# Second token tile turned by DMA instead of TensorE in the preparation, and the third tile's centring moved behind the first gate

### What does this kernel compute?

```python
xn = layernorm(x)
# recurrent branch s, low rank (8 and 32)
n  = layernorm(xn) * gamma + beta
h  = scan(n @ W_in + b_in, sigmoid(decay_logit))          # along the tokens
a  = xn + h @ W_out + b_out + n * D_skip
s  = a + relu((layernorm(a) * gamma + beta) @ W_down + b_down) @ W_up + b_up
# quantized branch, 8 bits, one scale per token and per column of the 2048 x 2048 kernel
y  = relu(fake_quant(xn) @ fake_quant(kernel) + fake_quant(bias))
out = x + s * silu(fake_quant(y))
```

### Which lines change?

The turns of z1 and i1 on TensorE leave the preparation. Tile 1's z is turned by DMA as soon as GpSimd has it; its integers are made by ScalarE behind the seeds of tile 0, brought to bf16 by GpSimd, and turned by DMA. Tile 1's statistics move behind the last column maximum (k15) and its load behind all column loads; the large constants are loaded ahead of k12. In the first pass of the loop tile 2 is centred behind the gate of tile 0, its absolute maximum stands behind the gated product, and its integers behind the four additions of tile 0. Later passes keep their order.

```diff
...
         by_pool = (4, 7, 10, 13)
-        turns = ["k0", "k1", "k2", "i0", "k3", "k4", "z0", "k5", "k6", "k7", "k8", "k9", "k10", "k11", "k12", "k13", "z1", "k14",
-                 "i1", "k15"]
+        turns = ["k0", "k1", "k2", "i0", "k3", "k4", "z0", "k5", "k6", "k7", "k8", "k9", "k10", "k11", "k12", "k13", "k14",
+                 "k15"]
         def turn(m):
             kind, n = turns[m][0], int(turns[m][1:])
...
                     out = kq3[:, 8 * h:8 * h + 8, 128 * n:128 * (n + 1)]
                 else:
                     out = (zT if kind == "z" else ixT)[n][:, 1024 * h:1024 * (h + 1)].rearrange("p (j f) -> p j f", f=128)
-                done = (f"T_{turns[m]}_{h}", "wup2" if turns[m] in ("z1", "i1") else None)
                 if engine is V:
-                    V.put(lambda e, out=out, src=src: e.tensor_single_scalar(out, src, -MAGIC, OP.add), *done,
+                    V.put(lambda e, out=out, src=src: e.tensor_single_scalar(out, src, -MAGIC, OP.add), f"T_{turns[m]}_{h}",
                           mark=f"C_{turns[m]}_{h}")
                 elif kind == "z":
                     S.put(lambda e, out=out, src=src: e.activation(out, src.bitcast(BF16), AF.Identity, bias=0.0, scale=1.0),
-                          *done, mark=f"C_{turns[m]}_{h}")
+                          f"T_{turns[m]}_{h}", mark=f"C_{turns[m]}_{h}")
                 else:
-                    S.put(lambda e, out=out, src=src: e.activation(out, src, AF.Identity, bias=cm1536[:], scale=1.0), *done,
+                    S.put(lambda e, out=out, src=src: e.activation(out, src, AF.Identity, bias=cm1536[:], scale=1.0), f"T_{turns[m]}_{h}",
                           "cm1536", mark=f"C_{turns[m]}_{h}")
         def k_rows(q):
...
         def v_wg():
             V.put(lambda e: e.tensor_copy(wg[:, 0:33], pu[0:9, 0:33]), "wg_mm", mark="wg")
-        def p_px_init():
-
-            for q in range(4):
+        def p_px_init(banks):
+
+            for q in banks:
                 P.put(lambda e, q=q: e.matmul(px[:, 512 * q:512 * (q + 1)], onesb[:], kq[:, 0:512], start=True, stop=True,
-                                              skip_group_check=True), f"C_i1_{q}" if q < 2 else f"C_k15_{q - 2}",
+                                              skip_group_check=True), f"C_k14_{q}" if q < 2 else f"C_k15_{q - 2}",
                       mark=f"px_init{q}")
...
         def g_z(c):
             _, ln = cell(c)
             G.put(lambda e: e.tensor_scalar(z_t, xc_t[c % 2][:], ln[:, 1:2], ln[:, 5:6], OP.mult, OP.mult),
-                  f"xc{c}", f"T_z{c - 1}_1" if 1 <= c <= 2 else f"zT{c - 1}" if c else None, prev=True, mark=f"z{c}")
+                  f"xc{c}", f"T_z{c - 1}_1" if c == 1 else f"zT{c - 1}" if c else None, prev=True, mark=f"z{c}")
         def turn_z(c):
             Y.dma(lambda e: e.dma_start_transpose(zT[c % 2].rearrange("p (j t) -> p j t", t=CH), z_t),
-                  d_z[c % 2], f"z{c}", f"p1_{c - 2}" if c >= 2 else None, mark=f"zT{c}")
+                  d_z[c % 2], f"z{c}", (f"p1_{c - 2}" if NB < 4 else f"pu{c - 2}") if c >= 2 else "wup2", mark=f"zT{c}")
         def s_center(c):
             st, _ = cell(c)
...
         def s_quant_x(c):
             st, _ = cell(c)
             S.put(lambda e: e.activation(ix16, xc_t[c % 2][:], AF.Identity, bias=c1536[:], scale=st[:, 4:5]),
-                  f"inv{c}", f"T_i{c - 1}_1" if 1 <= c <= 2 else f"ixT{c - 1}" if c else "c1536", mark=f"ix16_{c}")
+                  f"inv{c}", f"T_i{c - 1}_1" if c == 1 else f"ixT{c - 1}" if c else "c1536", mark=f"ix16_{c}")
         def g_ixb(c):
             G.put(lambda e: e.tensor_scalar(ixb, ix16, -MAGIC, 1.0, OP.add, OP.mult), f"ix16_{c}", mark=f"ixb{c}")
             Y.dma(lambda e: e.dma_start_transpose(ixT[c % 2].rearrange("p (j t) -> p j t", t=CH), ixb),
-                  d_i[c % 2], f"ixb{c}", f"y{c - 2}_3" if c >= 2 else None, mark=f"ixT{c}")
+                  d_i[c % 2], f"ixb{c}", f"y{c - 2}_3" if c >= 2 else "wout4", mark=f"ixT{c}")
         def s_bias(c, q):
...
                       "C_k3_0", "c40", mark=f"py_init{b}")
         def p_half(c, q, half):
+            p_part(c, q, 8 * half, 8 * half + 8)
+
+        def p_part(c, q, j0, j1):
             bank = py[q % 2]
-            turned = (f"C_k{4 * q + 3}_0", f"C_k{4 * q + 3}_1") if c == 0 and half == 0 else ()
-            lies = f"C_i{c}_1" if c < 2 else f"ixT{c}"
-            for j in range(8 * half, 8 * half + 8):
+            turned = (f"C_k{4 * q + 3}_0", f"C_k{4 * q + 3}_1") if c == 0 and j0 == 0 else ()
+            lies = f"C_i{c}_1" if c < 1 else f"ixT{c}"
+            for j in range(j0, j1):
                 P.put(lambda e, j=j: e.matmul(
                     bank[:], ixT[c % 2][:, 128 * j:128 * (j + 1)], kq[:, D * j + 512 * q:D * j + 512 * (q + 1)],
                     start=False, stop=(j == ND - 1), skip_group_check=True),
...
             for j in range(ND):
                 P.put(lambda e, j=j: e.matmul(pu[:, 0:NU], zt[:, 128 * j:128 * (j + 1)], wcat3[:, j, 0:NU],
                                               start=(j == 0), stop=(j == ND - 1), skip_group_check=True),
-                      (f"C_z{c}_1" if c < 2 else f"zT{c}") if j == 0 else None, "wcat" if c == 0 else None,
+                      (f"C_z{c}_1" if c < 1 else f"zT{c}") if j == 0 else None, "wcat" if c == 0 else None,
                       (f"b33_{c - 1}" if c >= 1 else "brow3") if j == 0 else None, mark=f"pu{c}" if j == ND - 1 else None)
         def p_skip(c):
...
         load_k(1)
         Y.dma(lambda e: e.dma_start(out=cst[:], in_=dcst), d_c, mark="consts")
         load_x(0)
-        for n in range(2, 13):
+        for n in range(2, 12):
             load_k(n)
-        load_x(1)
         for o, a, b in ((wo_st, 0, 512), (be_st, 512, 1024), (sk_st, 1024, 1536), (wu_st, 1536, 2560)):
             Y.dma(lambda e, o=o, a=a, b=b: e.dma_start(out=o, in_=dbig[:, a:b]), d_b, mark="big")
-        for n in range(13, 16):
+        for n in range(12, 16):
             load_k(n)
-        load_x(2)
-        load_x(3)
+        for c in range(1, 4):
+            load_x(c)
         g_fills()
         def scaled(n):
...
         p_half(0, 1, 0)
         p_half(0, 1, 1)
         step(12, 12)
+        step(13, 13)
+        k_rows(2)
+        step(14, 14)
+        s_rows(2)
+        v_evac(0, 0)
+        s_bias(0, 2)
+        step(15, 15)
+        g_piece("wout")
+        g_piece("wup")
+        p_gdrow(0)
+        s_gdrow(0)
+        p_wg()
         v_stats(1, 0)
         v_stats(1, 1)
         v_mean(1)
-        v_evac(0, 0)
-        step(13, 13)
-        k_rows(2)
         g_norm(1)
+        p_half(0, 2, 0)
+        step(16)
         s_center(1)
-        step(14, 14)
+        v_wg()
         g_z(1)
-        s_rows(2)
-        s_bias(0, 2)
-        v_evac(0, 1)
-        v_amax(1)
-        step(15, 15)
-        g_piece("wout")
-        g_piece("wup")
-        p_wg()
-        s_quant_x(1)
-        step(16)
-        v_wg()
-        g_piece("diag0")
-        p_gdrow(0)
-        p_half(0, 2, 0)
-        step(17)
-        s_gdrow(0)
+        turn_z(1)
         p_gdrow(1)
-        p_half(0, 2, 1)
         s_gdrow(1)
         k_rows(3)
+        p_half(0, 2, 1)
+        v_evac(0, 1)
+        step(17)
+        v_amax(1)
+        s_rows(3)
+        g_piece("diag0")
         g_piece("diag4")
-        step(18)
-        s_rows(3)
         g_piece("fills")
-        step(19)
-        back(19, S)
-        back(19, V)
         s_bias(0, 3)
-        p_px_init()
+        p_px_init((0, 1))
+        back(17, S)
+        back(17, V)
+        p_px_init((2, 3))
         p_low(0)
         p_half(0, 3, 0)
         v_low(0)
         p_uT(0)
         s_seed(0)
+        s_quant_x(1)
+        g_ixb(1)
+        v_evac(0, 2)
         s_bias(1, 0)
-        p_skip(0)
-        v_evac(0, 2)
         v_scan(0)
         v_skip(0)
         p_half(0, 3, 1)
+        p_skip(0)
         p_out(0)
+        v_proj(0)
+        s_square(0)
+        g_rstd2(0)
         v_stats(2, 0)
         v_stats(2, 1)
         v_mean(2)
-        v_proj(0)
-        s_square(0)
-        s_center(2)
         s_bias(1, 1)
         g_norm(2)
-        g_rstd2(0)
-        g_z(2)
-        turn_z(2)
         for i in range(1, NCH + 1):
             b, a, m = i + 2 < NCH, i + 1 < NCH, i < NCH
-            v_evac(i - 1, 3)
-            v_ymax(i - 1)
-            if i > 1:
+            if i == 1:
+
+                v_evac(0, 3)
+                v_ymax(0)
+                s_gate(0)
+                p_half(1, 0, 0)
+                p_low(1)
+                p_half(1, 0, 1)
+                v_hidden(0)
+                p_hfT(0)
+                v_low(1)
+                v_evac(1, 0)
+                v_hfa(0)
+                s_bias(1, 2)
+                s_center(2)
+                p_half(1, 1, 0)
+                p_up(0)
+                p_uT(1)
+                g_z(2)
+                turn_z(2)
+                v_gated(0)
+                for q in range(4):
```

(55 more changed lines are left out.)

### What does the profiler show before the change?

How to read it: one execution, slowest core, us unless ns; L and a number is a source line. 1 busy time by engine, 2 the same in 40 slices (tenths; PEclk the granted TensorE clock), 3 DMA queues, 4 the chain that set the end, 5 groups by cost and what they waited for, 6 DMA issues and landing times.

```text
span 619.5 us, 10127 instructions; the slowest of 8 cores (616.3 to 619.5 us)
## 1 busy us (share of the span) xinstructions
PE 562.0 (91%) x3570; PEld 277.3 (45%) x3570; DVE 515.0 (83%) x1182; ACT 522.9 (84%) x500; POOL 441.8 (71%) x708
## 2 busy tenths in 40 slices
PE   0458776999999999999999999999999999999993
PEld 0455553344444444444444444444444444444441
DVE  3899937698888888888888888888888899888855
ACT  2858868699999999899999999999999999999974
POOL 2568653578877777777777888777777777877740
PEclk9768779799999999999999999999999999999998
DMA  8998720477777776787776777666887677676423
GB/s 242 339 334 238 258 68 1 102 196 188 196 200 196 196 196 201 203 195 201 194 206 187 208 195 180 189 193 197 205 204 203 188 187 188 188 204 197 128 85 135
DMA packets 137523, 117.84 MB, mean 190 GB/s; under 512 B 126208, under 2 KB 126208, under 8 KB 127360
## 3 DMA queue, kind: packets, MB, share of 16 engines
q1 hardware_dynamic: 137472, 117.19, 68.2%
HBM read 52.17 MB, written 33.55 MB: 138 GB/s over the span
## 4 chain that ended last, share of the span: by engine, by line
PE 81%; DVE 7%; DMA 5%; ACT 3%; POOL 2%; SPq 1%; issue 1%; POOLq 0%; DVEq 0%
PE py L517 69%; PE pu L568 3%; PE px L644 3%; DMA g<-L_ffn_kernelT 3%; DMA x<-L_ffn_kernelT 2%; PE px L576 2%; DVE kst L333 2%; PE px L606 1%; PE pt L635 1%; DVE st L482 1%; ACT k L350 1%; PE pt L590 1%; ACT zT L387 1%; PE pu L603 1%; SPq L691 1%
## 5 line engine op out<-in xcount | busy, mean ns | idle before, releaser
L517 PE MATMUL py<-kq,ixT 128*128 128x512 bf16 x2048 | 466.3, 382 | 0.5 <-ACT py L502 0.5
L517 PEld LDWEIGHTS py<-kq,ixT 128*128 128x128 bf16 x2048 | 195.4, 98 | 227.4 <-issue 13.3
L656 POOL TENSOR_TENSOR x<-x,g 128x512 f32<-128x512 f32 x124 | 155.1, 1272 | 60.1 <-DVE g L651 57.7
L613 ACT ACTIVATE junk<-px 128x2048 bf16<-128x2048 f32 x32 | 60.1, 1878 | 50.7 <-PE px L606 50.7
L502 ACT ACTIVATE py<-brow,st 128x512 f32<-128x512 f32 x128 | 86.9, 679 | 3.5 <-DVE st L525 2.3
L525 DVE CUSTOM_DVE_ANT_0 t<-py,sc_bc,st 128x512 f32<-128x512 f32 x96 | 71.5, 745 | 21.9 <-PE py L517 21.7
L442 DVE BATCH_NORM_STATS2 t<-x 128x6 f32<-128x512 f32 x128 | 81.4, 680 | 2.3 <-DMA x<-L_attn_x 2.3
L651 DVE TENSOR_TENSOR g<-px,g 128x512 f32<-128x512 f32 x124 | 77.0, 683 | 3.2 <-PE px L644 3.2
L482 DVE TENSOR_REDUCE st<-xc 128x1 f32<-128x2048 f32 x32 | 72.8, 2276 | 0.9 <-ACT xc L475 0.9
L466 POOL TENSOR_SCALAR zix<-xc,ln 128x2048 bf16<-128x2048 f32 x32 | 65.5, 2045 | 3.7
L491 ACT ACTIVATE zix<-xc,c,st 128x2048 f16<-128x2048 f32 x32 | 66.6, 2082 | 0.0
(11 more groups left out here) (162 smaller groups left out, 623.2 us busy)
## 6 DMA issues: line engine op xcount, KB each, us to landing
x<-L_attn_x SPq DMA_DIRECT2D x32, 1024.0 KB, 5.3
out<-x SPq DMA_DIRECT2D x31, 1024.0 KB, 4.1
x<-L_ffn_kernelT SPq DMA_DIRECT2D x7, 1024.0 KB, 14.7
g<-L_ffn_kernelT SPq DMA_DIRECT2D x3, 1024.0 KB, 16.4
t<-L_ffn_kernelT SPq DMA_DIRECT2D x2, 1024.0 KB, 15.8
xc<-L_ffn_kernelT SPq DMA_DIRECT2D x2, 1024.0 KB, 16.6
spare<-L_ffn_kernelT SPq DMA_DIRECT2D x2, 1024.0 KB, 16.9
out<-x SPq DMA_DIRECT2D x4, 256.0 KB, 2.0
```

Source lines behind the costliest of these rows:

```text
L517: P.put(lambda e, j=j: e.matmul(bank[:], ixT[c % 2][:, 128 * j:128 * (j + 1)], kq[:, D * j + 512 * q:D * j + 512 * (q + 1)], start=False, ...
L656: G.put(lambda e: e.tensor_tensor(x_t[c % 4][:, 512 * q:512 * (q + 1)], x_t[c % 4][:, 512 * q:512 * (q + 1)], g_t[:, 512 * q:512 * (q + 1) ...
```

### How long did it take before?

| what | before |
|---|---|
| time, median of three runs | 621.19 us |
| the profiled execution | 621.07 us, span of its slowest core 619.5 us |
| TensorE busy | 562.0 us (91%) |
| ScalarE, VectorE, GpSimd busy | 522.9, 515.0, 441.8 us |
| statistics of x, a quarter tile (VectorE, L442) | 0.680 us |
| absolute maximum of a tile (VectorE, L482) | 2.276 us |
| integers of a tile (ScalarE, L491), their bf16 form (GpSimd, L495) | 2.082 us, 1.897 us |

### What was predicted before the run?

Settled loop bound by gapless TensorE from 124.25 us. Preparation wins 6 us, most goes back (about 5 us idle); that row becomes 121 to 123 us, some 2.5 us gained: 618.7 us, range 616.0 to 621.3 us.

### Faster or slower?

The kernel now needs 0.83% less time.

| | before | changed |
|---|---|---|
| median time | 621.11 us (4 runs) | 615.85 us (615.37 to 616.31, 4 runs) |
| ratio, 95% interval | | 0.9917 (0.9900 to 0.9934) |
| profiled execution, span of its slowest core | 621.07, 619.5 us | 615.62, 614.1 us |
| first tile's low-rank product starts (slowest core) | 94.64 us | 84.36 us |
| third tile's first product starts (slowest core) | 124.25 us | 118.45 us |

The last line of the table (619.5 - 124.25 and 614.1 - 118.45) says that the loop's settled part kept its length: all of the difference was made before the third tile's first product, as the prediction took it.

The account below looks back on a forecast made before the run.

Parts of the forecast that it names:

- TensorE's wait of 3.34 us for the tile's z: Preparation before the change: TensorE waits this long for the second tile's z, then turns it and later its integers.
- the preparation's term: Preparation up to the first tile's low-rank product: 6 us won, its start near 88.5 us instead of 94.64 us.
- the last column maximum about 4 us earlier: VectorE in the preparation: the maximum, before at 75.36 us, starts about 4 us earlier with turns gone and statistics behind.
- its quantizing near 82 us: End of the preparation: the last column is quantized near 82 us instead of 90.22 us.
- the low-rank product near 88.5 us: TensorE: the first tile's low-rank product comes near 88.5 us instead of 94.64 us.
- the new order of the loop's first pass wins what remains: First pass: third tile's centring and maximum no longer precede the first tile's hidden row, whose transpose waited 4.37 us.
- both delays: First pass: third tile's integers behind four GpSimd additions, their DMA landing near 121 us; TensorE waits shortly for the skip.
- The idle stretch for the second tile's integers: TensorE after the low-rank product: idles about 5 us before the second tile's integers are ready.
- the transposing DMA: Second tile's integers: transposing by DMA takes 4.3 us, part of 8.3 us in series after the seeds.
- The rival: Ahead of the steady loop: integers 3 us later or two transposing DMAs of 6 us, giving 622.8 us; slower 0.14.
- the 99.5 us forecast: Second tile's integers, begun near 91 us after the seeds, lie ready for TensorE near 99.5 us.
- The low clock behind the idle stretch: TensorE after idling for the second tile's integers: a low clock can take another microsecond.

### Why the forecast fell short of the gain

The forecast was 618.7 us (616.0 to 621.3 us); measured were 615.85 us against 621.11 us before. The direction was right, the size was half of it.

**The main cause of the measured outcome** is that the preparation ends earlier: the first tile's low-rank product, the first work behind it, starts at 84.36 us instead of 94.64 us on the slowest core. 4.5 us of these 10.3 us are lost again before the third tile's first product, which comes 5.8 us earlier; the settled loop then passes the shift on to the end unchanged. Three runs stand between the kernel before and the changed one, each with one part more, so they split the 10.3 us (one profiled execution each):

| the first tile's low-rank product starts at | slowest core | median of the 8 cores |
|---|---|---|
| kernel before | 94.64 us | 93.01 us |
| the second tile's two turns by DMA, nothing else | 92.68 us | 89.42 us |
| and the rest of the preparation in its new order, but not the two parts below (the first pass is new too; it lies behind this product) | 89.42 us | 86.85 us |
| and the second tile's statistics, centring, z and maximum behind the last column maximum | 87.60 us | 86.96 us |
| and the loads in their new order: the changed kernel | 84.36 us | 83.62 us |

No part makes most of it. The order of the loads is worth 3.2 to 3.3 us at this row; in time, with the second tile's load and the constants put back between the blocks k12 and k13 of the kernel matrix and all else as changed, the kernel took 619.02 us, that is 3.2 us, or 2.8 us by the ratios, of the 5.3 us. The two turns moved to the DMA are worth 2.0 to 3.6 us at this row; alone, on the kernel before, they made it 618.96 us, 2.2 us faster. The rest of the order is worth 2.6 to 3.3 us, and the later statistics, with the old loads, are not told apart from nothing (1.8 us on the slowest core, 0.1 us the other way in the median). The new order of the loop's first pass is a loss: with the old order put back the kernel took 612.24 us, 3.6 us less.

What the turns cost before was more than TensorE's wait of 3.34 us for the tile's z, which the forecast named. Behind it ScalarE stood 3.89 us (3.0 to 3.9 us on seven of the eight cores) before it copied the turned z out of PSUM, because the buffer still held constants that GpSimd had not taken yet, and this copy lies on the chain of waits that decided the end:

```profile
83.91 1.94 ACT L387 ACTIVATE zT<-px 128x1024 bf16<-128x1024 bf16 x2 [3.89 <-POOL wup L264]
```

**The step that failed: the preparation's term, 6 us, was mis-sized; it measured 10.3 us.** The forecast put the last column maximum about 4 us earlier, its quantizing near 82 us and the low-rank product near 88.5 us; measured were 5.4 us, 78.19 us and 84.36 us. The sum counted what left VectorE and TensorE, and left the loads out altogether. With the loads in their old order the chip gives 81.31 us and 87.60 us, nearly the forecast's numbers: the missing term is the loads' 3.2 us. That they come so close is in part luck: the last maximum then starts only 2.3 us earlier (73.08 us instead of 75.36 us) and not 4 us, and the quantizing follows it after 8.2 us and not after the 10.6 us that the forecast implied. The row that should have led to the loads was in the trace of before: the maximum of block k13 at 65.90 us waited 0.64 us for a DMA (as on two other cores) although VectorE had 2.9 us of the second tile's statistics to do in front of it. Taking that work away in front of such a wait gains nothing by itself; with the old loads VectorE stood 4.88 us there and the maximum started at 66.04 us. What made room was that the tile's 1 MB no longer stands in front of k13, and that the constants' 1.25 MB move in the stretch from 45 to 50 us, in which the DMA queues had been 0.31 busy.

**The second step that failed: that the new order of the loop's first pass wins what remains.** It costs 3.6 us. The wait of 4.37 us of the transpose of the first tile's hidden row, seen before, was taken for a gain to be had. But the same change makes TensorE stand 5.28 us for the second tile's integers, and VectorE does the third tile's maximum in that time for nothing: with the old order put back, the hidden row was ready at 99.15 us (97.29 + 1.86) and its transpose came at 101.91 us without a wait. Behind it the new order only delays. The third tile's integers stand behind all four additions on GpSimd (112.11 us instead of 106.70 us), and its maximum stands in front of the second tile's evacuation, scan and skip on VectorE; TensorE waits 2.17 us for the first and 0.59 + 0.78 + 0.27 = 1.64 us for the others. The forecast had both delays in its sum and still called the pass a win, since it compared with the wait of before and not with the old order on the new preparation.

**What held.** From the low-rank product to the third tile's first product the forecast implied about 33.5 us; it took 34.1 us (118.45 - 84.36). The idle stretch for the second tile's integers was put at 5 us and measured 5.28 us; the transposing DMA landed in 4.3 us, as before. The rival, integers that start 3 us later than thought or two transposing DMAs of 6 us each, did not come: the product that needs the integers started at 94.71 us instead of the 99.5 us forecast, 4.8 us earlier, of which 4.1 us are the preparation's. Its time does not follow from its terms either: 3 us, or twice 1.7 us, on 618.7 us make 621.7 or 622.1 us, not 622.8 us.

**The low clock behind the idle stretch.** Behind the 5.28 us without work the eight products took 3.57 us instead of 1.89 us and the sixteen small ones 1.19 us instead of 0.71 us, some 2.2 us together; from 90 to 100 us the granted clock was 0.66 in the changed kernel on every core and 1.00 before, so part of that stretch ran at the lower of the two levels, 1.2 GHz. The forecast gave it one microsecond.

**The last column's quantizing** closed up on its maximum, and the runs show by which part: it started 14.2 to 14.9 us behind it before on the eight cores, 9.1 to 11.3 us with the turns alone, 5.0 to 6.0 us with the rest of the new order as well, and 8.2 us on every core once the second tile's statistics and maximum stand between the two.

**Left open:** what the later statistics are worth by themselves with the loads early.

### What carries over to other kernels?

When work is taken from in front of an instruction, look whether that instruction also waits for a transfer; if it does, the list of loads is part of the sum, and a load that waits for a buffer holds up those behind it that wait for nothing. A wait seen in the trace of before is not a gain to be had when the same change puts a longer idle stretch beside it: compare two orders on the new timeline, not the new order with the old wait. And undo the parts of a change one at a time, since here one part took back 3.6 us of what the others had won.

### What was not expected of the hardware?

- Two loads between k12 and k13, each hardly to be measured alone, cost 3.2 us together: with the tile alone put back the kernel took 616.46 us, with the constants alone 616.70 us, with both 619.02 us, against 615.85 us. VectorE waited 2.30 us for TensorE behind k13's maximum in any case. With the constants alone k13 came 1.04 us late, which fits into that; with the tile alone it was there in time; with both VectorE stood 4.88 us for it.
- The cores pass the same point at different times, and the slowest sets the metric. Before, the maximum of k13 started between 63.0 and 65.9 us on the eight cores, and on three of them, the slowest among them, VectorE had waited for its load; in the changed kernel it started between 59.8 and 61.3 us, without such a wait on any core.
- With the old first pass put back, a small VectorE operation (the hidden row, 128 x 64) took 1.86 us instead of 0.25 us when GpSimd was turning out a z tile (97.05 to 99.09 us); it ended at 99.15 us, just behind it, and in the kernel before it took 1.89 us beside the same work. The Trainium skill, SBUF — State Buffer, section "SBUF: two separate sides", says that GpSimd and certain VectorE operations share one pair of ports, which the first to come keeps for its whole instruction. By that rule, if this operation is one of those, the end just behind GpSimd's is what one would see; the trace agrees, with its 0.06 us between the two ends. It cost nothing in the run with the old pass, where TensorE came to it 2.8 us later; in the kernel before, where TensorE stood waiting for it, it is some 1.6 us (1.89 - 0.25) of the transpose's wait of 4.37 us, by estimate.
